# Adaptive layer-norm block on 8 cores: the reciprocal root of each layer norm moves from GpSimd's power to ScalarE's logarithm and exponential

## The edit

The power on GpSimd (`inverse_root` there) and the addition of epsilon on VectorE (`eps_of`) go. ScalarE takes the logarithm of variance plus epsilon (epsilon comes in as the bias) and the exponential of minus half of it, for the same tiles. One table set that holds both functions is loaded by hand at the head of ScalarE's program. The places in ScalarE's program: norm 0 after the first exponential and copy; norms 1 and 2 after the copy into `state_wo`; norm 3 behind the last exponentials of the attention; norm 4 at the very end, behind the scaled copies of the experts' outputs.

```diff
--- before.py
+++ after.py
@@ -33,6 +33,7 @@
 NEG = -1e30
 HALF = N // 2
 TH = T // 2
+LOG_AND_EXP = 6
 EB_ROWS = 64
 EB_COLS = NE * C // EB_ROWS
 PAIRED = (1, 2)
@@ -151,7 +152,7 @@
             return cols[:, k:k + 1]
 
 
-        half = sb("half", [P, T])
+        eps = sb("eps", [P, 1])
         warm = sb("warm", [P, 1])
         still = sb("still", [P, 512], BF16)
         plus = sb("plus", [P, 4])
@@ -182,7 +183,7 @@
         NORMS = 5
         stats = [sb(f"stats{k}", [P, T, 6]) for k in range(NORMS)]
         mv = [sb(f"mv{k}", [P, T, 2]) for k in range(NORMS)]
-        ve = [sb(f"ve{k}", [P, T]) for k in range(NORMS)]
+        log_var = [sb(f"log_var{k}", [P, T]) for k in range(NORMS)]
         rstd = [sb(f"rstd{k}", [P, T]) for k in range(NORMS)]
 
 
@@ -211,10 +212,10 @@
 
         x_in, first_in, keys_in, early_in, vectors_in, late_in, mask_in, ones_in, experts_in = sems(
             "x_in first_in keys_in early_in vectors_in late_in mask_in ones_in experts_in")
-        half_set, warm_set, still_set, plus_set, ones_set, vaug_zero, vaug_ones, least_set = sems(
-            "half_set warm_set still_set plus_set ones_set vaug_zero vaug_ones least_set")
-        ln_stats, ln_mean_var, ln_var_eps, ln_rstd = ([sems(f"{n}{k}")[0] for k in range(NORMS)] for n in (
-            "ln_stats", "ln_mean_var", "ln_var_eps", "ln_rstd"))
+        eps_set, warm_set, still_set, plus_set, ones_set, vaug_zero, vaug_ones, least_set = sems(
+            "eps_set warm_set still_set plus_set ones_set vaug_zero vaug_ones least_set")
+        ln_stats, ln_mean_var, ln_log, ln_rstd = ([sems(f"{n}{k}")[0] for k in range(NORMS)] for n in (
+            "ln_stats", "ln_mean_var", "ln_log", "ln_rstd"))
         exp_done, silu_step, mod_cols_ps, mod_rows_ps, colmod_ready, bias_ps, gate_rows_step, gate_rows_ready, rows_ready = sems(
             "exp_done silu_step mod_cols_ps mod_rows_ps colmod_ready bias_ps gate_rows_step gate_rows_ready rows_ready")
         bk_ready, bv_ready, lnb_ready, bias_ready, xg_ready, wkv_plus, wq_plus, wmodkv_ready = sems(
@@ -349,24 +350,15 @@
             @blk.gpsimd
             def _(pool):
                 nc.gpsimd.memset(warm[:], 0.0).then_inc(warm_set, 1)
-                nc.gpsimd.memset(half[:], -0.5).then_inc(half_set, 1)
+                nc.gpsimd.memset(eps[:], EPS).then_inc(eps_set, 1)
                 nc.gpsimd.memset(plus[:, 0:4:2], 0.0).then_inc(plus_set, 1)
                 nc.gpsimd.memset(plus[:, 1:4:2], 1.0).then_inc(plus_set, 1)
                 nc.gpsimd.memset(xn[:, :, C:C + 1], 1.0).then_inc(ones_set, 1)
-
-                def inverse_root(k, tile, n):
-
-                    pool.wait_ge(ln_var_eps[k], n)
-                    nc.gpsimd.tensor_tensor(rstd[k][:, tile], ve[k][:, tile], half[:, tile], ALU.pow).then_inc(ln_rstd[k], 1)
-
 
                 nc.gpsimd.memset(vaug[:], 0.0).then_inc(vaug_zero, 1)
                 pool.wait_ge(vaug_zero, 1)
                 for k in range(2):
                     nc.gpsimd.memset(v_columns(k)[..., D:D + 1], 1.0).then_inc(vaug_ones, 1)
-                pool.wait_ge(half_set, 1)
-                for h in range(2):
-                    inverse_root(0, halves(h)[0], h + 1)
 
                 pool.wait_ge(keys_in, 16)
                 pool.wait_ge(first_in, 16)
@@ -385,10 +377,6 @@
                 for h in range(2):
                     t, _ = halves(h)
                     nc.gpsimd.tensor_tensor(xg[:, t], xs[:, t], rows(x_bias[:], TH), ALU.add).then_inc(xg_ready, 1)
-                for h in range(2):
-                    inverse_root(1, halves(h)[0], h + 1)
-                for h in range(2):
-                    inverse_root(2, halves(h)[0], h + 1)
 
                 pool.wait_ge(rows_ready, 1)
                 pool.wait_ge(xn2_ready, T)
@@ -431,9 +419,6 @@
                             diag, pattern = p[:].rearrange("p (s c) -> p s c", c=P)[:, 0::step // P], [[0, 2], [1, P]]
                         nc.gpsimd.affine_select(diag, diag, pattern=pattern, compare_op=ALU.is_ge, fill=0.0, base=0,
                                                 channel_multiplier=-1).then_inc(masked, 1)
-                for h in range(2):
-                    inverse_root(3, halves(h)[0], h + 1)
-
                 for t in range(T):
                     pool.wait_ge(x3n_ready, t + 1)
                     nc.gpsimd.tensor_tensor(mix[t][:, 4], x3n[:, t], w1B, ALU.mult).then_inc(x3_gain, 1)
@@ -444,19 +429,29 @@
                     pool.wait_ge(e_low, t + 1)
                     pool.wait_ge(e_high, t + 1)
                     nc.gpsimd.tensor_tensor(mix[t][:, 0:4], mix[t][:, 0:4], mix[t][:, 5:9], ALU.add).then_inc(e_add, 1)
-                for t in range(T):
-                    inverse_root(4, slice(t, t + 1), t + 1)
 
             @blk.scalar
             def _(act):
                 act.dma_start(first_sb[:], first).then_inc(first_in, 16)
 
+                nc.scalar.add_instruction(mybir.InstLoadActFuncSet(name=nc.get_next_instruction_name(), act_func_set_id=LOG_AND_EXP, ins=[], outs=[]))
                 act.wait_ge(warm_set, 1)
                 nc.scalar.activation(warm[:], warm[:], ACT.Exp)
+
+                def inverse_root(k, lo, hi, n):
+
+                    act.wait_ge(ln_mean_var[k], hi)
+                    nc.scalar.activation(log_var[k][:, lo:hi], mv[k][:, lo:hi, 1], ACT.Ln, bias=eps[:]).then_inc(ln_log[k], 1)
+                    act.wait_ge(ln_log[k], n)
+                    nc.scalar.activation(rstd[k][:, lo:hi], log_var[k][:, lo:hi], ACT.Exp, scale=-0.5).then_inc(ln_rstd[k], 1)
 
                 act.wait_ge(first_in, 16)
                 nc.scalar.activation(silu[:, 0:1], c_col, ACT.Exp, scale=-1.0).then_inc(exp_done, 1)
                 nc.scalar.activation(turn_rhs[:, 0:C], ident, ACT.Copy).then_inc(turn_ready, 1)
+
+                act.wait_ge(eps_set, 1)
+                for h in range(2):
+                    inverse_root(0, h * TH, (h + 1) * TH, h + 1)
 
                 act.wait_ge(colmod_ready, 1)
                 for k in range(2):
@@ -474,6 +469,11 @@
 
                 act.wait_ge(sw_ps, 1)
                 nc.scalar.activation(state_wo[:, 0:C], turned_bank[:, 0:C], ACT.Copy).then_inc(sw_ready, 1)
+
+                for h in range(2):
+                    inverse_root(1, h * TH, (h + 1) * TH, h + 1)
+                for h in range(2):
+                    inverse_root(2, h * TH, (h + 1) * TH, h + 1)
 
                 act.wait_ge(colmod_ready, 2)
                 act.wait_ge(xn2T_ps, 2)
@@ -523,6 +523,9 @@
                         act.wait_ge(scores_ps, n + 1)
                         nc.scalar.activation(probs[g % 2][k][:], bank[n % 3], ACT.Exp, scale=SCALE).then_inc(exp_probs, 1)
 
+                for h in range(2):
+                    inverse_root(3, h * TH, (h + 1) * TH, h + 1)
+
                 act.wait_ge(x3T_ps, 1)
                 nc.scalar.activation(x3T[:, 0:HALF], x3T_bank[0][:, 0:HALF], ACT.Identity, bias=col(B1), scale=col(W1)).then_inc(x3T_by_act, 1)
                 act.wait_ge(gate_step, STEP["shifted"])
@@ -535,6 +538,8 @@
                         at = (e - FOUR) * C
                         last = nc.scalar.activation(mix[t][:, e + 1], e_bank[t][:, 1, at:at + C], ACT.Copy, scale=gates[:, 5, t, e:e + 1])
                     last.then_inc(e_high, 1)
+                for t in range(T):
+                    inverse_root(4, t, t + 1, t + 1)
 
             @blk.tensor
             def _(pe):
@@ -849,11 +854,6 @@
                     dve.wait_ge(ln_stats[k], t + 1)
                     nc.vector.bn_aggr(mv[k][:, t], stats[k][:, t]).then_inc(ln_mean_var[k], 1)
 
-                def eps_of(k, lo, hi):
-
-                    dve.wait_ge(ln_mean_var[k], hi)
-                    nc.vector.tensor_scalar(ve[k][:, lo:hi], mv[k][:, lo:hi, 1], EPS, None, ALU.add).then_inc(ln_var_eps[k], 1)
-
                 def normalise(k, t, src, dst, done):
 
                     dve.wait_ge(ln_rstd[k], t // TH + 1)
@@ -868,12 +868,10 @@
                 for t in range(TH):
                     mean_of(0, t)
                 stats_of(0, 3, xs[:, 3])
-                eps_of(0, 0, TH)
                 for t in range(TH, T):
                     mean_of(0, t)
                 dve.wait_ge(exp_done, 1)
                 nc.vector.tensor_scalar(silu[:, 1:2], silu[:, 0:1], 1.0, None, ALU.add).then_inc(silu_step, 1)
-                eps_of(0, TH, T)
                 dve.wait_ge(silu_step, 1)
                 nc.vector.reciprocal(silu[:, 2:3], silu[:, 1:2]).then_inc(silu_step, 1)
                 dve.wait_ge(silu_step, 2)
@@ -963,13 +961,11 @@
                 mean_of(1, 0)
                 mean_of(1, 1)
                 stats_of(1, 3, out_of(3, 0))
-                eps_of(1, 0, TH)
                 mean_of(1, 2)
                 mean_of(1, 3)
 
                 dve.wait_ge(mod_cols_ps, 2)
                 nc.vector.tensor_tensor(colmod[:, 2:4], vb_bank[:, 2:4], plus[:, 2:4], ALU.add).then_inc(colmod_ready, 1)
-                eps_of(1, TH, T)
```

(6 more changed lines are left out.)

## The computation

```python
def _layernorm(x, axis=-1, eps=1e-05):
    m = jnp.mean(x, axis=axis, keepdims=True)
    v = jnp.var(x, axis=axis, keepdims=True)
    return (x - m) / jnp.sqrt(v + eps)
...
    def _L0_attn_ref(x, Wq, bq, Wk, bk, Wv, bv, Wo, bo, ln_g, ln_b):
...
        q = x + jnp.einsum('bnc,cd->bnd', x, Wq) + bq
        ks = x[None] + jnp.einsum('bnc,kcd->kbnd', x, Wk) + bk[:, None, None, :]
        vs = x[None] + jnp.einsum('bnc,kcd->kbnd', x, Wv) + bv[:, None, None, :]
...
        states = jnp.einsum('kbhnd,kbhne->kbhde', ks, vs)
        state = jnp.prod(states, axis=0)
        out = jnp.einsum('bhnd,bhde->bhne', q.astype(jnp.float32), state)
...
        out = (out - mu) / jnp.sqrt(var + 1e-05) * ln_g + ln_b
        out = jnp.einsum('bnc,cd->bnd', out, Wo) + bo
        return out

    def _L0_ffn_ref(x, in_proj_w, in_proj_b, out_proj_w, out_proj_b, gate_w, gate_b, expert_w, expert_b, ln1_w, ln1_b, ln2_w, ln2_b):
...
        def _layer_norm(x, w, b):
            mu = jnp.mean(x, axis=-1, keepdims=True)
            var = jnp.mean(jnp.square(x - mu), axis=-1, keepdims=True)
            return (x - mu) * jax.lax.rsqrt(var + LN_EPS) * w + b
...
        attn = jax.nn.softmax(scores, axis=-1)
        ctx = jnp.einsum('bhqk,bkhd->bqhd', attn, v).reshape(B, S, E)
        attn_out = ctx @ out_proj_w.T + out_proj_b
        x1 = _layer_norm(x + attn_out, ln1_w, ln1_b)
        gates = jax.nn.softmax(x1 @ gate_w.T + gate_b, axis=-1)
        _, top_idx = jax.lax.top_k(gates, TOP_K)
...
        moe_out = jnp.sum(sel * top_gates[..., None], axis=2)
        return _layer_norm(x1 + moe_out, ln2_w, ln2_b)
    x = L0_attn_x
    mod = (_silu(L0_c) @ L0_wmod).reshape(L0_c.shape[0], 6, 1, -1)
...
    h = _layernorm(x, axis=-1) * (1 + ca) + sa
    x = x + ga * _L0_attn_ref(h, L0_attn_Wq, L0_attn_bq, L0_attn_Wk, L0_attn_bk, L0_attn_Wv, L0_attn_bv, L0_attn_Wo, L0_attn_bo, L0_attn_ln_g, L0_attn_ln_b)
    h = _layernorm(x, axis=-1) * (1 + cb) + sb
    x = x + gb * _L0_ffn_ref(h, L0_ffn_in_proj_w, L0_ffn_in_proj_b, L0_ffn_out_proj_w, L0_ffn_out_proj_b, L0_ffn_gate_w, L0_ffn_gate_b, L0_ffn_expert_w, L0_ffn_expert_b, L0_ffn_ln1_w, L0_ffn_ln1_b, L0_ffn_ln2_w, L0_ffn_ln2_b)
    return x
```

## The kernel as it stood

| | us |
|---|---|
| median of 3 runs | 120.53 (119.55 to 122.05) |
| the profiled execution | 119.21 |
| its span, slowest core (core 0), clock 0.825 | 117.5 |
| its shortest core (core 1), clock 0.915 | 109.1 |

### Its profile

One profiled execution on the slowest core, in us unless ns is written; L12 is line 12 of the kernel. 1 busy time (PEld: TensorE's weight loads), 2 busy tenths in 40 slices (PEclk: granted clock), 3 DMA queues, 4 the chain that ended last, 5 costly groups with the idle time before them and its releaser, 6 DMA issues.

```text
span 117.5 us, 1619 instructions; the slowest of 8 cores (109.1 to 117.5 us)
## 1 busy us (share of the span) xinstructions
PE 98.9 (84%) x544; PEld 46.5 (40%) x544; DVE 71.8 (61%) x195; ACT 40.2 (34%) x86; POOL 41.1 (35%) x94
## 2 busy tenths in 40 slices
PE   5769678858759879389999999999899999899950
PEld 2257556326327334132324434233223354542740
DVE  0480667999965488928435655553420676289992
ACT  5123030013723626333107645336286000138300
POOL 5092045445930003212013342305075009604642
PEclk9999999999995899855555555555899995999999
DMA  3999820000062505650071600000000000000003
GB/s 58 240 217 240 281 85 0 3 0 6 0 206 89 162 15 135 123 144 7 3 180 22 180 5 4 6 1 1 1 0 0 6 0 0 0 3 0 0 2 88
DMA packets 4394, 7.37 MB, mean 63 GB/s; under 512 B 1117, under 2 KB 3037, under 8 KB 4384
## 3 DMA queue, kind: packets, MB, share of 16 engines
q1 hardware_dynamic: 4242, 7.08, 23.3%
q10 hardware_dynamic: 144, 0.20, 0.9%
HBM read 6.18 MB, written 1.05 MB: 62 GB/s over the span
## 4 chain that ended last, share of the span: by engine, by line
PE 52%; DVE 22%; DMA 11%; issue 5%; ACT 3%; POOL 2%; SPq 2%; POOLq 1%; DVEq 0%
PE psum L542 50%; DMA vectors_sb<-in_vectors 8%; DMA q_st<-neg 3%; DVE zs L1172 3%; POOL rstd L360 2%; DVE mx L1045 2%; DVE hs L998 2%; DVE mix L1158 1%; DVE stats L845 1%; DVE parts L1027 1%; DVE rest L1021 1%; PE psum L718 1%; ACT probs L524 1%; DVE mv L850 1%; ACT parts L492 1%
## 5 line engine op out<-in xcount | busy, mean ns | idle before, releaser
L1045 DVE TENSOR_REDUCE mx<-psum 128x2 f32<-128x1024 f32 (+3 forms) x32 | 25.2, 822 | 16.7 <-PE psum L542 16.5
L524 ACT ACTIVATE probs<-psum 128x512 f32<-128x512 f32 x40 | 21.8, 598 | 24.0 <-PE psum L542 23.9
L432 POOL TENSOR_SCALAR_AFFINE_SELECT probs<-probs 128x256 f32<-128x256 f32 (+1 forms) x40 | 14.7, 367 | 42.2 <-ACT probs L524 41.4
L542 PE MATMUL psum<-q_st,k_st 74*128 74x384 bf16 (+2 forms) x64 | 18.8, 408 | 2.2 <-DMA q_st<-neg 1.7
L542 PE MATMUL psum<-still 128*128 128x512 bf16 x43 | 13.5, 460 | 1.3 <-DVE still L841 1.3
L542 PE MATMUL psum<-probs,vaug 128*18 128x512 f32 (+3 forms) x128 | 14.5, 565 | 0.0
L360 POOL TENSOR_TENSOR rstd<-ve,half 128x2 f32<-128x2 f32 (+1 forms) x12 | 8.0, 673 | 14.9 <-DVE ve L855 14.9
L542 PE MATMUL psum<-mask_bf,ident_bf 128*128 128x128 bf16 x64 | 10.1, 277 | 2.9 <-DVE mx L1045 1.9
L542 PE MATMUL psum<-k_rows,q_rows 32*128 32x512 bf16 (+3 forms) x64 | 11.1, 390 | 0.0
L542 PEld LDWEIGHTS psum<-q_st,k_st 74*128 74x128 bf16 x64 | 5.6, 115 | 14.0 <-issue 5.7
L542 PEld LDWEIGHTS psum<-mask_bf,ident_bf 128*128 128x128 bf16 x64 | 6.3, 125 | 10.4 <-issue 4.2
(11 more groups left out here) (159 smaller groups left out, 132.1 us busy)
## 6 DMA issues: line engine op xcount, KB each, us to landing
q_st<-qD SPq DMA_DIRECT2D x4, 288.0 KB
k_st<-kD SPq DMA_DIRECT2D x12, 96.0 KB
late_sb<-in_late SPq DMA_DIRECT2D x1, 896.0 KB, 12.2
vectors_sb<-in_vectors SPq DMA_DIRECT2D x1, 516.0 KB, 9.9
experts_sb<-in_experts SPq DMA_DIRECT2D x1, 516.0 KB, 3.6
early_sb<-in_early SPq DMA_DIRECT2D x1, 512.0 KB, 7.8
pick<-in_picks SPq DMA_DIRECT2D x1, 512.0 KB, 10.5
kD<-parts SPq DMA_DIRECT2D x3, 128.0 KB
```

The source lines that it names most:

```text
L432: nc.gpsimd.affine_select(diag, diag, pattern=pattern, compare_op=ALU.is_ge, fill=0.0, base=0, channel_multiplier=-1).then_inc(masked, 1)
L524: nc.scalar.activation(probs[g % 2][k][:], bank[n % 3], ACT.Exp, scale=SCALE).then_inc(exp_probs, 1)
L542: return nc.tensor.matmul(dst, lhsT, rhs, start=start, stop=stop, **flags)
L1045: last = nc.vector.tensor_reduce(mx[:, h:h + 2, qt], slot[:, :, lo:lo + (qt + 1) * P], AX_X, ALU.max)
```

## Expected

TensorE was taken to bound attention, and short dependent VectorE steps waiting for GpSimd roots the layer norms. Gains of 0.2, 0.5 and 0.9 us, the rest 0, sum to 1.6 of 120.5 us: 118.9 us, range 117.3 to 120.5.

## Measured

The kernel now needs 3.2% less time.

| | before, us | the change, us |
|---|---|---|
| the comparison that the prediction is held against (4 executions each) | 120.27 (119.55 to 122.05) | 116.17 (115.67 to 116.57) |
| the profiled execution | 119.21 | 115.67 |
| its slowest core's span | 117.5 | 114.0 (core 5) |
| all executions of this study, 26 and 10 | 120.13 | 116.9 |

The ratio of the comparison is 0.9675, 95% interval 0.957 to 0.978: faster, by 4.1 us. Over all executions it is 116.9 / 120.13 = 0.973, interval about 0.96 to 0.99 by resampling them.

A forecast was written before the change was run, and what follows sets the result against it.

The forecast's parts named there:

- attention's term of 0: Attention, bound by TensorE and not entered by the change: 0 us gained.
- The price of a root: Each root: two dependent ScalarE activations with hand-over, 0.45 us, replace GpSimd's 0.70 us power and 0.15 us epsilon addition.
- Norms 1 and 2: Second and third layer norms: 0.2 us, limited by VectorE's next steps, and 0.5 us more, both halves' roots being ready.
- Norm 3: Fourth layer norm: 0 us, since TensorE runs six filler products until 99.47 us and normalised rows would come sooner anyway.
- The last norm: End of kernel: 0.9 us, from final addition, power and hand-overs becoming 0.45 us and VectorE's turns shortening about 0.1 us per tile.
- Norm 0: First layer norm: 0 us, since the chain waits there for the bias vectors, which land at 12.2 us.
- The rival: Attention begins sooner, TensorE gets less clock: a 0.03 drop costs some 3 us, ending about 122 us; no separate chance given.

## Review

### Why the prediction was wrong

The mechanism and the sum of the layer norms' steps were nearly right in size, the time and its range were not: 118.9 us was forecast, with 117.3 to 120.5 us, and four executions gave a median of 116.17 us, 4.1 us below the kernel before where 1.6 us was expected.

**The main cause of the measured outcome.** The layer norms' dependent chains became 1.9 us shorter: 0.68 us at norms 1 and 2 (8.24 to 7.56 us between fixed points of the program, on all eight cores), 0.14 us right behind them, up to 0.2 us at norm 3 (8.3 to 8.1 us on cores at the full clock, nothing clear on the others) and 0.9 us at the last norm (11.72 to 10.82 us, on all eight cores). That is what the change does. Kernels with a part of the change confirm it: with the roots of norms 0 to 2 alone on ScalarE the stretch of norms 1 and 2 took 7.56 us and the last 11.57, with those of norms 3 and 4 alone 8.24 (on seven of eight cores) and 10.83.

The other 2.2 us of the first comparison did not come again: when the same kernel ran once more it was 1.75 us faster than the kernel before (118.32 against 120.07 us). Over all executions the mean span of the eight cores fell from 113.3 to 111.3 us, 2.0 us, near the 1.9 of the stretches. Medians of a few executions are too coarse for parts of this size: the norms 0 to 2 alone gave 117.85 and the last two alone 118.93 us, beside 120.19; together 3.6 us, about twice what the stretches add up to.

**The step that failed: attention's term of 0, and the range drawn around it.** The prediction treated attention as a constant. On eight cores with the same instructions it took 53.1 to 60.4 us before, 54.5 to 58.0 us in the change's first profiled execution and 53.6 to 68.1 us in another kernel with the same attention. The start differs too: the first product with `state_wo` began between 14.4 and 20.4 us on the eight cores of the change. The time is the longest of eight such sums, and the kernel before ran from 115.60 to 123.45 us within one comparison. A range of 1.6 us to either side left no room for this.

How the difference came about is known in part only. The four first executions of the change had slowest cores of 114.0 to 114.8 us, six later ones 113.9 to 117.9 us. But the slowest core stood about as far above the mean of its execution in both (4.0 and 4.3 us); it is the mean of all eight cores that was lower the first time, 110.4 against 112.0 us, without overlap. Chance in which core is the slowest does not explain this, and its cause stays open.

As a lasting effect of the change, 0 for attention is supported within limits: the mean granted clock was 0.862 when the change ran again and 0.863 over the kernel before, and a kernel that held attention back by 0.38 us ran in 117.89 us, not slower than the 118.32 us without that, with the same mean span (111.9 and 112.0 us). An effect of the earlier start on the clock that is worth up to about 1.3 us is not excluded.

**The price of a root.** Forecast 0.45 us. It is 0.53: the exponential takes 0.20 us, but the logarithm 0.29 (293 against 203 ns). The logarithm takes its bias from a tile. What goes with such an operand is seen on other activations of the change, all from PSUM: a copy of 128x128 takes 278 ns (`turn_rhs`, `state_wo`), with a scale from a tile 376 (`mix`); 128x512 takes 592 ns with none (`q_rows`, to bf16), 687 with a bias (`qT`), 777 with a bias and a scale (`hT`). The steps are 90 to 98 ns, so the bias can account for the difference; no run has a logarithm without it. Against what it replaced, a power of 0.70 us with 0.15 us of epsilon ahead of it, a root saved 0.3 us where 0.4 was forecast, and in norm 2 only one of the two roots is left in the chain.

**Norms 1 and 2.** 0.2 and 0.5 us were forecast, 0.7 together; 0.68 was measured. The split is 0.33 up to the first `xs` (norm 1's normalised rows) and 0.35 from there to `hc`, the first product behind norm 2: the rows of norm 2 were all normalised 0.5 us sooner after that `xs`, but 0.14 us of it was lost again before `hc` began. The first `hc` then took 0.99 instead of 1.13 us, a gain of 0.14 us that no term of the prediction had.

**Norm 3.** Forecast 0, measured up to 0.2 us, a small miss. The reason given, that TensorE's six filler products (products of zeros) run longer than the rows need, holds on cores at the low clock, where they take 2.7 us (cores 0 and 7 before). At the full clock, on the other six, they take 1.5 us, and before the change TensorE then waited 0.62 us for the second half of the normalised rows; in the change it does not. Half of the 0.2 us is something else: the subtraction `lead` in the gates takes VectorE 0.42 us, where it took 0.52 or 0.53 on those six cores (0.41 on cores 0 and 7).

**The last norm.** Forecast 0.9 us, measured 0.9, in part by luck. The forecast let the last root with its hand-overs go from 0.9 to 0.45 us and, by what is left of its 0.9, gave about as much to VectorE's turns, at 0.1 us for each tile. Measured are 0.3 us for the root and 0.4 us for two turns in a row, which went from 1.18 to 0.98 us each. The rest, some 0.15 us, is a wait of VectorE ahead of the first product with the gates that went away; it went away too where the last norm's roots were left on GpSimd (11.72 to 11.57 us), so it is not the root's, and its cause is open.

**Norm 0.** Forecast 0. With norm 0's root left on GpSimd the kernel took 117.64 us, and whole 118.32 and 116.17 us. Nothing shows, though with this spread a few tenths would not. The wait for the bias vectors, given as the reason, is there on three of the eight cores before (0.7 to 2.7 us ahead of `bk_row`, on core 0 until 12.31 us) and on two in the change (1.2 and 1.8 us); on the others the same operation waits 0.6 to 1.4 us for a product of TensorE.

**The rival** (attention is granted less clock for an earlier start) did not come about: it would have shown as a lower mean clock and a longer mean span, and the mean span fell. Its price was read from clocks of 0.825 to 0.915; those are of the slowest and the shortest core, and the lowest clock of the eight was 0.816, on a core of 115.9 us.

### What to carry to other kernels

Where a kernel on several cores is timed by its slowest one, look first at how far its cores lie apart in one execution (here 8.4 us, five times the effect that was forecast), and let that set the range. A few executions that lie close together prove little: four within 0.9 us had a median 2.15 us below six later ones of the same kernel. Read the change itself from the stretches between fixed points of the program, which agreed within 0.03 us on nearly all cores. In a chain of small dependent operations, count how often one comes back on the engine that is bound: an operation less on VectorE in each of two turns gave 0.4 us, the faster root 0.3.

### What the runs showed of the hardware

A power of two elements per partition took GpSimd 0.70 us (before, `rstd`); a logarithm and an exponential on ScalarE took 0.53 us for the same tile, with the hand-over of 0.03 us between them (the change, 291 and 204 ns).

TensorE at its low clock stayed there for very different times on cores with one program: before the change from 49.25 to 83.0 us on core 0 and from 49.75 to 56.25 us on core 1, read in steps of 0.25 us. In stretches of 5 us, core 0 was at 0.50 in every stretch from 50 to 80 us, with TensorE busy for nearly all of it; core 1 of the same execution was back at the full clock soon after one such stretch (and fell again for one, from 70 to 75 us):

```profile
core 0: us, PE busy (x) PEld busy (x) DVE busy (x) ACT busy (x) POOL busy (x), PEclk, DMA share, GB/s
...
45.00:50.00 5.00, 2.77 (x25) 1.28 (x22) 4.34 (x7) 2.51 (x5) 1.80 (x5) 0.91 0.65 152
50.00:55.00 5.00, 4.76 (x27) 1.86 (x31) 2.23 (x4) 2.28 (x4) 1.40 (x4) 0.50 0.32 81
55.00:60.00 5.00, 5.00 (x30) 1.36 (x30) 3.24 (x6) 0.60 (x1) 0.41 (x1) 0.50 0.17 50
60.00:65.00 5.00, 5.00 (x34) 2.13 (x27) 2.05 (x4) 2.15 (x4) 1.40 (x4) 0.50 0.35 73
```

```profile
core 1: us, PE busy (x) PEld busy (x) DVE busy (x) ACT busy (x) POOL busy (x), PEclk, DMA share, GB/s
...
45.00:50.00 5.00, 2.82 (x25) 1.31 (x24) 3.20 (x5) 2.26 (x5) 1.60 (x5) 0.96 0.48 125
50.00:55.00 5.00, 5.00 (x27) 1.42 (x25) 3.58 (x6) 1.42 (x3) 1.20 (x4) 0.50 0.17 40
55.00:60.00 5.00, 4.86 (x47) 2.09 (x45) 3.58 (x6) 2.08 (x5) 0.99 (x3) 0.86 0.44 116
60.00:65.00 5.00, 4.93 (x47) 2.28 (x43) 4.17 (x7) 4.59 (x10) 3.31 (x9) 1.00 0.42 113
```

The clock shows two levels, 0.50 and 1.00: of the 420 steps of 0.25 us up to 105 us, all but 5 on core 0 and 6 on core 1 have one of the two, and other values are stretches with both. Both cores fell after the same stretch, with TensorE busy 2.8 of 5 us. What let one of them return and not the other was not tried; in attention they differ by 7.3 us. That one program gets different stretches at the low clock is what these two cores show; no run here shows why.
